# Down projection of 192 rows as 128 rows and paired 64-row tails, with a later start of most normalisations

### What does this kernel compute?

```python
x = x + tanh(g_xattn[0]) * xattn0(layernorm(x), ctx)   # q, k, v projections; softmax(q k^T) v, for each of 8 batches
x = x + tanh(g_ffn[0]) * ffn0(layernorm(x))
x = x + tanh(g_xattn[1]) * xattn1(layernorm(x), ctx, mask)
x = x + tanh(g_ffn[1]) * ffn1(layernorm(x))

def ffn0(x):                       # 2048 tokens x 512
    combine = route(x)             # softmax over 32 experts, top 8, the last 4 rerouted by similarity
    for e in range(32):            # gate_up_proj[e]: 384 x 512, down_proj[e]: 512 x 192
        g, u = split(x @ gate_up_proj[e].T)          # 192 columns each
        y = y + silu(g) * u @ down_proj[e].T * combine[:, e]
    return y
```

### What was edited?

The down projection of the first mixture is split into the first 128 rows (`down_first`) and the other 64 rows, which are done for two tiles at a time (`down_rest`), one on the array's rows 0 to 63 and one on rows 64 to 127. The second one's weights are copied to partitions 64 to 127 by ScalarE (`copy_tail`). VectorE scales outputs in pairs, from four banks instead of two, and GpSimd issues gathers and scatters in pairs. Each expert's down weights come in three DMAs.

At the start, the context and two small inputs are issued from ScalarE's queue and the projections of the context come first; only two batches are normalised before the first softmax, the others in the loop. In the second mixture, the waits for the shared expert's outputs stand before the third tile on TensorE and before the first output on VectorE.

```diff
...
             for q, (lo, hi) in enumerate(PARTS):
                 sp.dma_start(X[:, lo:hi, :], x_v[:, lo:hi, :]).then_inc(x_in[q], 16)
                 if q == 0:
-                    sp.dma_start(gain_in[:], gains.to_broadcast([P, 4])).then_inc(w_in, 16)
                     sp.dma_start(W[:], w_qkv).then_inc(w_in, 16)
-                    sp.dma_start(WB[:], b_qkv).then_inc(w_in, 16)
-                    sp.dma_start(C, context(0)).then_inc(ctx_in, 16)
             sp.dma_start(gate0_sb[:], gate0).then_inc(routing_in, 16)
             sp.dma_start(gate1_sb[:], gate1).then_inc(routing_in, 16)
             sp.wait_ge(const_ok, 4)
                     (M0["up_load_a"], M0["up_load_b"])[b], 16)
             def load_down0(e, b):
-                sp.dma_start(wdn[0:FH, b:b + 1, :, :], w_down[bass.ds(e, 1), :, :, :].rearrange("e p k l -> p e k l")).then_inc(
-                    (M0["down_load_a"], M0["down_load_b"])[b], 16)
+                rows = w_down[bass.ds(e, 1), :, :, :].rearrange("e p k l -> p e k l")
+                over = P - FH
+                for dst, src in ((wdn[0:FH, b:b + 1, 0, :], rows[:, :, 0, :]),
+                                 (wdn[FH:P, b:b + 1, 0, :], rows[0:over, :, 1, :]),
+                                 (wdn[0:FT, b:b + 1, 1, :], rows[over:FH, :, 1, :])):
+                    sp.dma_start(dst, src).then_inc((M0["down_load_a"], M0["down_load_b"])[b], 16)
...
+                if pairs:
+                    for b in range(4):
+                        take(b, b + 1)
+                    add(0, 1, None, None)
+                    add(1, 2, None, 16)
+                    with pool.Fori(1, quads - 1) as i:
+                        for b in (0, 2):
+                            for k in range(2):
+                                take(b + k, at(i, 4, b + k + 1))
+                            for k in range(2):
+                                add((b - 2) % 4 + k, at(i, 4, b + k - 1), at(i, 32, 8 * b - 16), earlier_experts(i * 4 + b + k - 2))
+                    for b in range(6):
+                        add((b + 2) % 4, quads * 4 + (b - 5), quads * 32 + (b // 2 * 16 - 48), earlier_experts(quads * 4 + (b - 6)))
+                    return
...
+            act.dma_start(C, ctx[bass.ds(0, 1), :, :].rearrange("a (j p) l -> p (a j) l", p=P)).then_inc(ctx_in, 16)
+            act.dma_start(WB[:], b_qkv).then_inc(w_in, 16)
+            act.dma_start(gain_in[:], gains.to_broadcast([P, 4])).then_inc(w_in, 16)
             act.wait_ge(const_ok, 2)
+            act.activation(negmax4[:, 0:1], eps_t[:], ACT.Sqrt)
...
-            project(0)
+            project(0, (2, 3, 0, 1))
...
                     act.activation(gi[b][:], lst_i[m][:, bass.ds(ahead, 1)], ACT.Copy).then_inc(M["gi_ok"], 1)
+            def copy_tail(g, n):
+                e = act.value_load(tab[0][0:1, bass.ds(g, 1)], min_val=0, max_val=E0 - 1)
+                act.wait_ge(M0["down_weights"], e + 1)
+                if not isinstance(n, int):
+                    act.wait_ge(M0["down_mm"], n * 2 - 1)
+                act.activation(wtail[FT:P, :].rearrange("p (a l) -> p a l", a=1), wdn[0:FT, bass.ds(e % 2, 1), 1, :],
+                               ACT.Copy).then_inc(M0["tail_ok"], 1)
...
+                        copy_tail(1, 1)
                 with act.Fori(1, quads - 1) as i:
                     for b in range(4):
                         hidden(at(i, 4, b))
                         take_rows(M, m, at(i, 4, b + 1), b, i * 4 + b + 4)
+                        if m == 0 and b % 2 == 0:
+                            copy_tail(i * 4 + (b - 1), at(i, 2, b // 2))
...
+            def down_first(b, n, e, wd):
+                pe.wait_ge(M0["down_weights"], e + 1)
+                pe.wait_ge(M0["ht_ready"], n)
+                if not isinstance(n, int):
+                    pe.wait_ge(M0["y_ready"], n - 2)
+                pe.matmul(bank[3 + b][:], hT[:, 2 * (b % 2), :], wd, start=True, stop=False)
+            def down_rest(b, wds):
+                for k, (rows, wd) in enumerate(zip((slice(0, FT), slice(FT, P)), wds)):
+                    pe.matmul(bank[3 + b + k][:], hT[rows, 2 * k + 1, :], wd, start=False, stop=True,
+                              tile_position=(k * FT, 0)).then_inc(M0["down_mm"], 1)
+            def hidden_transposes0(n, odd):
+                pe.wait_ge(M0["hm_ready"], n)
+                for k, lo in enumerate((0, FT if odd else P)):
+                    mm = pe.transpose(bank[2][:, k * P:(k + 1) * P], hm[:, lo:lo + P], ident[:])
+                mm.then_inc(M0["ht_mm"], 1)
...
-                def tile(b, g, n, e):
+                def first(b, g, e):
+                    down_first(b, g + 1, e, wd[:, bass.ds((e % 2), 1), 0, :])
+                def rest(b, n, e):
+                    pe.wait_ge(M0["tail_ok"], n)
+                    down_rest(b, [wd[0:FT, bass.ds((e % 2), 1), 1, :], wtail[FT:P, :]])
+                def tile(b, g, n, e, half=None):
                     tr(b, n)
+                    if m == 0:
+                        first((b - 2) % 4, g - 2, e[b - 2])
+                        if b % 2:
+                            rest((b - 3) % 4, half, e[b - 3])
+                        e[b] = expert_of(g)
+                        hidden_transposes0(g, not b % 2)
+                        up(g, e[b])
+                        return
                     down(M, b % 2, g - 1, size, e[b - 2], lambda k: place(wd, e[b - 2], k))
                     e[b] = expert_of(g)
...
             shared_down(3)
             pe.wait_ge(table_ok[1], 1)
-            pe.wait_ge(MS["scaled"], T)
-            experts(M1, 1, w1_sb, w2_sb, F1, P, G1)
+            experts(M1, 1, w1_sb, w2_sb, F1, P, G1, lambda: pe.wait_ge(MS["scaled"], T))
...
+            def norm0(n):
+                for j in range(TB):
+                    norm(0, XL[:, bass.ds(n * TB + j, 1), :], n * TB + j, xl_ready)
             for n, parts in ((1, range(1)), (2, range(1, len(PARTS)))):
                 lo, hi = PARTS[parts[0]][0], PARTS[parts[-1]][1]
                 moments(0, lo, hi)
                 inverse(0, lo, hi, n)
                 dve.wait_ge(mv_ok[0], hi)
-                for t in range(lo, hi):
-                    norm(0, XL[:, t:t + 1, :], t, xl_ready)
+                norm0(n - 1)
...
             softmax(0)
-            with dve.Fori(0, NB - 1) as i:
+            def next_batch(i, ahead):
                 attn_out(i)
+                if ahead:
+                    norm0(i + 2)
                 outputs(i)
                 softmax(i + 1)
                 for d in range(TB):
                     row_stats(1, i, d, dve_attn1, at(i, 6, 6 + 5 + d))
+            with dve.Fori(0, NB - 2) as i:
+                next_batch(i, True)
+            next_batch(NB - 2, False)
             attn_out(NB - 1)
...
+            def hidden_out0(n, b):
+                dve.wait_ge(M0["ht_mm"], n)
+                dve.tensor_copy(hT[:, 2 * (b % 2):2 * (b % 2) + 2, :],
+                                bank[2][:, 0:2 * P].rearrange("p (k q) -> p k q", k=2)).then_inc(M0["ht_ready"], 1)
...
-                        weights((b + 1) % 4, e[b + 1], ahead)
+                        weights((b + 1) % 4, e[b + 1], ahead, g if not isinstance(g, int) or g > 2 else None)
+                    if m == 0:
+                        hidden_out0(g + 1, b)
+                        if b % 2 == 0 and not first:
+                            for k in range(2):
+                                y(g + (k - 2), (b - 2 + k) % 4, e.get(b + k - 2), free)
+                        return
                     hidden_out(M, g + 1, size)
                     if not first:
+                        if free is None:
+                            for s in outputs_gone:
+                                dve.wait_ge(s, 16 * T // 2)
                         y(g - 1, (b - 1) % 4, e[b - 1], free)
...
             def weighted0(g, b, ed):
-                dve.tensor_scalar(Y[b][:], bank[3 + b % 2][:], cw[:, b:b + 1], None, ALU.mult).then_inc(M0["y_ready"], 1)
+                dve.tensor_scalar(Y[b][:], bank[3 + b][:], cw[:, b:b + 1], None, ALU.mult).then_inc(M0["y_ready"], 1)
...
             dve.wait_ge(biases_in, 32)
             dve.wait_ge(lists_ok, 2)
-            for b in range(2):
-                dve.wait_ge(out_stored[b], 16 * T // 2)
-            experts(M1, 1, G1, P, middle1, weighted1, E1, True)
...
```

More of the change, by code:

```diff
@@ L26 @@
 FH = F0 // 2
+FT = F0 - P
 THRESHOLD = 0.5
@@ L171, in flamingo_kernel @@
         wup = wbuf[:, 0:2 * KC * 2 * F0].rearrange("p (b c f) -> p b c f", b=2, c=KC)
+        wtail = sb("wtail", [P, L])
         wdn = wbuf[:, 2 * KC * 2 * F0:].rearrange("p (b k l) -> p b k l", b=2, k=2)
@@ L267, in flamingo_kernel @@
         ct_in = [sem(f"ct_in{b}") for b in range(2)]
-        x3_in = [sem(f"x3_in{q}") for q in range(len(PARTS))]
         (normed2_ok, xnT4_mm, xnT4_ok, scores4_mm, masked4_ok, max4_ok, exp4_ok, attnT4_mm, attnT4_ok, rsum4_ok, readout4_mm, dve4) = (
@@ L280, in flamingo_kernel @@
```

(73 more changed lines are left out.)

### Where does the old version spend its time?

One profiled execution on the slowest core, in us unless ns is written; L12 is line 12 of the kernel. 1 busy time (PEld: TensorE's weight loads), 2 busy tenths in 40 slices (PEclk: granted clock), 3 DMA queues, 4 the chain that ended last, 5 costly groups with the idle time before them and its releaser, 6 DMA issues.

```text
span 1198.6 us, 15913 instructions
## 1 busy us (share of the span) xinstructions
PE 1059.0 (88%) x3775; PEld 594.0 (50%) x3777; DVE 516.0 (43%) x1320; ACT 287.6 (24%) x636; POOL 409.8 (34%) x320
## 2 busy tenths in 40 slices
PE   6699999883197999999999999949989999899996
PEld 3355555441043555555555555536633444566663
DVE  5733444569962333333333333336651230344443
ACT  3122232231042222222222222224332221222221
POOL 2600000010001555555555555444260114355563
PEclk9799999996556999999999999969999999999998
DMA  9011001040001777888787777663222123477673
GB/s 292 1 43 62 35 35 35 18 158 1 9 0 44 168 178 187 185 189 213 166 208 183 189 165 188 145 238 106 88 106 105 38 106 128 95 163 160 135 146 56
DMA packets 60987, 142.75 MB, mean 119 GB/s; under 512 B 14871, under 2 KB 14999, under 8 KB 60448
## 3 DMA queue, kind: packets, MB, share of 16 engines
q0 software_dynamic: 25984, 51.56, 23.5%
q1 hardware_dynamic: 34976, 90.88, 22.2%
HBM read 105.63 MB, written 47.51 MB: 128 GB/s over the span
## 4 chain that ended last, share of the span: by engine, by line
PE 79%; DVE 10%; DMA 4%; issue 3%; ACT 2%; DVEq 1%; POOL 0%; SPq 0%; POOLq 0%; ACTq 0%
PE bank L1008 21%; PE bank L979 15%; PE bank L828 5%; PE bank L856 5%; PE bank L1111 5%; PE bank L1101 5%; PE bank L812 4%; PE bank L793 4%; PE bank L961 3%; PE bank L1054 3%; PE bank L1072 2%; PE bank L801 2%; PE bank L985 2%; PE bank L876 2%; DVE XL L1159 1%
## 5 line engine op out<-in xcount | busy, mean ns | idle before, releaser
L1008 PE MATMUL bank<-wbuf,XE 128*128 x640 | 221.9, 490 | 1.2 <-ACT XE L686 1.0
L979 PE MATMUL bank<-wbuf,hT 96*128 x320 | 150.7, 593 | 0.7 <-issue 0.7
L1008 PEld LDWEIGHTS bank<-wbuf,XE 128*128 128x128 f32 x640 | 116.2, 192 | 66.4 <-issue 3.6
L1407 DVE COPY hT<-bank 96x256 f32<-96x256 f32 (+1 forms) x116 | 48.8, 421 | 122.0 <-PE bank L985 122.0
L708 ACT ACTIVATE sg<-bank 128x192 f32<-128x192 f32 x80 | 26.5, 331 | 306.4 <-PE bank L1008 306.4
L513 POOL DMA_INDIRECT x_d<-Y,si x40 | 63.5, 1588 | 93.9 <-DVE Y L1465 48.1
L1462 DVE TENSOR_TENSOR hm<-bank,sg 128x192 f32<-128x192 f32 x80 | 28.6, 358 | 151.1 <-ACT sg L708 151.1
L513 POOL DMA_INDIRECT x_d<-XL,si x40 | 63.5, 1587 | 80.2 <-DMA x_d<-Y,si 30.8
L686 ACT ACTIVATE XE<-bank 128x512 f32<-128x512 f32 x116 | 68.8, 593 | 22.3 <-PE bank L856 13.9
L979 PEld LDWEIGHTS bank<-wbuf,hT 96*128 96x128 f32 x320 | 54.4, 190 | 39.7 <-issue 39.4
L1008 PE MATMUL bank<-cbuf,XE 128*128 x288 | 70.4, 388 | 2.4 <-ACT XE L686 2.4
(11 more groups left out here) (231 smaller groups left out, 1567.1 us busy)
## 6 DMA issues: line engine op xcount, KB each, us to landing
wbuf<-w_up SPq DMA_DIRECT2D x32, 768.0 KB, 4.8
wbuf<-w_down SPq DMA_DIRECT2D x32, 384.0 KB, 5.4
cbuf<-w SPq DMA_DIRECT2D x16, 512.0 KB, 4.9
qkv<-ctx SPq DMA_DIRECT2D x8, 512.0 KB, 3.6
x_d<-X SPq DMA_DIRECT2D x8, 512.0 KB, 2.8
rows_d<-XL SPq DMA_DIRECT2D x4, 1024.0 KB, 6.1
cbuf<-ctx_t SPq DMA_DIRECT2D x8, 512.0 KB, 4.1
cbuf<-ctx SPq DMA_DIRECT2D x8, 512.0 KB, 3.5
```

The costliest lines, as they stand in the source:

```text
L979: mm = pe.matmul(bank[3 + b][:], hT[0:size, k, :], wd(k), start=(k == 0), stop=(k == 1))
L1008: mm = pe.matmul(bank[1][:, 0:width], XE[:, c, :], place(wu, e, c), start=(c == 0), stop=(c == KC - 1))
```

### What were the times without the change?

| what | value |
|---|---|
| median of three runs | 1203.97 us |
| profiled execution, its span | 1200.32 us, 1198.6 us |
| busy: PE, DVE, ACT, POOL | 1059.0, 516.0, 287.6, 409.8 us |
| chain that ended last | PE 79%, DVE 10%, DMA 4%, issue 3% |
| down projections, L979 on wbuf (96 rows) | 150.7 us in 320 instructions |
| stretch 430 to 720 us: PE busy | all of it, at a granted clock of 1.00 |

### What did the forecast say?

The prediction took TensorE to bind the first mixture and VectorE's 14 normalisations the start. Its terms summed as 1204 - 13 - 3 - 15 = 1173 us, range 1154 to 1190.

### Faster or slower?

The kernel now needs 1.4% less time.

The changed kernel takes 1187.2 us (median of four runs, 1185.01 to 1192.61) against 1203.96 us: a ratio of 0.9858, 95% interval [0.9815, 0.9902]. That is a gain of 1.4%, clear of the noise but less than the 2% from which a kernel counts as faster here. The profiled executions have spans of 1183.3 and 1198.6 us, 15.3 us apart.

| stretch | before | after | difference |
|---|---|---|---|
| start to the lists of the first mixture | 371.26 us | 357.32 us | -13.94 us |
| first mixture, to the third layer's first transposes | 422.67 us | 423.90 us | +1.23 us |
| from there to the end | 404.67 us | 402.08 us | -2.59 us |

A forecast was written before the change was run, and what follows sets the result against it.

The forecast's parts named there:

- 13 us from the start: Program start: 12 of 14 normalisations leave VectorE's row before the first softmax maximum, 12 x 1.08 = 13 us off the path.
- 3 us from the second mixture: Second mixture: its first tile no longer waits 3.00 us for the shared expert's last outputs, about 3 us.
- 15 us from the first mixture: First mixture: overlapping tails of the down projection give 17 us over 40 pairs, of which 15 us are kept.
- the third term: The first mixture's 15 us, from the overlap of the two 64-row tails of each pair on TensorE.
- The likeliest case: First mixture's tails: second tail's first instruction lies over the first tail's second; a pair takes 7 x 0.43, 17 us gained.
- the forecast's third case: First mixture's tails on TensorE overlap wholly; a pair takes 6 x 0.43, 34 us gained.
- its case for the other side: First mixture: no overlap, array switches cost two slots of 0.43 us a pair, 34 us, scatters on path: 1222 us; slower 0.03.
- GpSimd's paired scatters: First mixture: scatters issued in pairs, a new expert's waiting 2.78 us for the one before; reason to keep 15 of 17 us.
- ScalarE's tail copies and VectorE's paired outputs: First mixture: both were said to fit into the idle time of their engines; no size given.

### Why was the prediction right in sum, and where it was not?

**The total came out inside the range, by terms that were partly wrong.** 1173 us was forecast as 13 us from the start, 3 us from the second mixture and 15 us from the first mixture; 1187.2 us was measured. The first two terms held and the third was nil. That the time still lies inside 1154 to 1190 us is owed to the width of the range, as 1204 - 13 - 3 = 1188 us is what is left without the third term. Faster had a chance of 0.93; the gain of 1.4% falls short of the 2% that count as faster, so that the outcome is "the same", which had 0.04.

**The main cause of the measured gain is the start of the program, not the new down projection.** Fourteen normalisations in a row had stood ahead of the first softmax; two stand there now, the first maximum starts at 25.88 instead of 40.55 us, and the first mixture's lists are ready 13.94 us earlier. The forecast was 12 x 1.08 = 13 us for the twelve that left the row. The new order of inputs and projections at the start brought nothing up to there: TensorE's scores of the first batch start at 23.96 us, before at 23.90. What comes earlier is VectorE's softmax behind them, so that the first batch's product with the values starts at 39.44 instead of 53.62 us. With only the start and the second mixture's waits changed and the first mixture left as before, the kernel took 1186.83 us (ratio 0.9875, against 0.9858 for the whole change).

**The second mixture's waits: forecast 3 us, measured 2.59 us** for all that lies behind the first mixture. (In the four other kernels of this case that have this change and leave nothing out, the stretch is 1.5 to 2.9 us shorter than before.) Before, the chain of waits had 3.00 us without work between the shared expert and the first tile's transposes, and 1021.61 - 1016.95 = 4.66 us to its up projection; after, that up projection starts 1006.59 - 1003.92 = 2.67 us behind the shared expert, released through ScalarE, GpSimd and the queue engine. So the wait for the shared expert's last outputs did not go, as forecast; it moved to the up projection, where 2.25 us of it are left:

```profile
1003.95 0.70 ACT Y L803
...
1004.71 1.27 POOL Y L582
...
1006.59 2.67 PE bank L1066 x8
```

(the chain of after, 995 to 1012 us).

**The step that failed is the mixture's 15 us, and it failed in three sizes.**

1. *The overlap of the tails was undersized.* The likeliest case had the second tail's first instruction over the first tail's second, three slots of 0.43 us for a pair instead of four, 17 us in all, of which 15 were kept. The trace shows both tails starting together in both slots, two slots: 34 us, the forecast's third case. With both tails on the same rows of the array the pair took 10.26 instead of 9.41 us, so the overlap is worth 0.85 us, two slots. The Trainium skill, "TensorEngine Tiling (Array Packing)", section Key Properties, states that different tiles can execute weight loads and matmuls in parallel; by that the trace agrees, with starts 0.01 us apart.
2. *The price of splitting the array had no term in the likeliest case.* With one matmul over the full height in the tails' place the pair took 9.06 us, with the split 9.41: 0.35 us a pair, 14 us over 40 pairs. The kernel with both tails on the same rows shows the same price: 10.26 us for its pair, 0.34 more than the 9.92 of before with as many slots. The forecast named such a price in its case for the other side, as 0.86 us a pair. The Trainium skill, in the same section of "TensorEngine Tiling (Array Packing)", says that a change of the tiling mode drains TensorE. The trace agrees so far as weight loads, which otherwise run ahead, here wait: on both sides of the tails the weight queue shows 0.76 us idle (TensorE's weight loads of after, 608 to 611 us).

```profile
609.54 0.18 PEld L1031 LDWEIGHTS bank<-wbuf,hT 64*128 64x128 f32 x1 [0.76 <-issue]
...
610.60 0.20 PEld L1037 LDWEIGHTS bank<-ident,hm 128*128 128x128 f32 x2 [0.76 <-issue]
```

3. *What a faster TensorE runs into was sought at the wrong engine.* 34 - 14 = 20 us were left, and 19.3 us went into seven places where up weights were announced too late. That is the sum of what the tiles there took above 5.31 or 4.10 us: 14.1 us of waiting, 3.9 us because the up projection behind two of the stops took 4.54 instead of 2.58 us (the granted clock was 0.53 in 528 to 530 us, behind one of them, and 1.00 right after), and 1.3 us because it took 2.84 behind the five others. The forecast had looked at GpSimd's paired scatters and kept 2 us for them; within the mixture TensorE never waited for a gather, but for the very first, or for the outputs. The two lines of after below are the longest stop (idle and releaser in brackets) and the window behind it, with the busy times of the engines and then the granted clock, 0.53:

```profile
525.99 4.54 PE L1066 MATMUL bank<-wbuf,XE 128*128 x8 [2.61 <-SPq L356]
...
528.00:530.00 2.00, 2.00 (x4) 1.00 (x3) 0.00 (x0) 0.00 (x0) 0.00 (x0) 0.53 0.59 130
```

**The cause of the stops is the order of waits in one DMA queue engine.** For each expert it issued the up load, waited for the earlier expert's tails, issued three down loads (1.6 us where before one took 0.33), waited for the up load, announced it, waited for the down load, and only then went on to the next expert. An expert has 2.5 tiles on average, and all seven stops fall behind an expert of two. An up load was issued up to 10.4 us after the expert whose weights it replaces had ended on TensorE; before the change it was up to 4.4 us. Three runs settle this. With the announcement alone moved ahead the waits behind the three issues went, but others took their place, behind up loads that were issued late because the queue engine stood at the landing of a down load (13.3 us in all, 1188.49 us). With the next up load also issued before the wait for the down load's landing, no wait for up weights was left and the time was 1173.25 us. With the down loads left out of the loop it was 1170.54 us, and the mixture kept its full 20.4 us. Bandwidth, landing times and scatters are thereby excluded as the main cause of these stops: the second of these kernels moves the same bytes (142.76 MB). How much of the row came from three DMAs instead of one, and how much from the later end of paired tails, was not taken apart; in the five stops the issues are 1.6 of the 1.9 us between the tails and the announcement.

**What the forecast had right without a number:** ScalarE's tail copies and VectorE's paired outputs did fit. With the down loads left out, and no stop left, TensorE kept 5.31 and 4.10 us over all pairs. Some of GpSimd's cost did show, at the end of the mixture: TensorE's wait for the third layer's first rows is 16.6 us instead of 14.8, and the chain there runs through the last scatters one after the other. With the queue engine's waits reordered and the stops gone that wait was 21.6 us in the profiled execution, and its chain ran through scatters from 600 us on; with the down loads left out it was 17.3 us. So the forecast was right that GpSimd's scatters could come onto the path, though the stops hid it here. Whether the pairing of the scatters is the reason was not tested.

### What carries over to other kernels?

Before a tile on a busy engine is made shorter, write down the row of waits of the queue that feeds it, for the shortest stretch it has to cover (here an expert of two tiles, 9.41 us), and compare that with the new tile time: a prefetch loop that was just in time becomes the limit, and the gain comes back as waits. In such a loop, issue the next load ahead of every wait that it doesn't need, and change the whole row at once; moving a single announcement only moved the stops. Where the array is split for two half-height matmuls, count two slots saved and one price of 0.35 us for going there and back: here 0.86 - 0.35 = 0.51 us a pair.

### What was not expected of the hardware?

- Two 64-row f32 matmuls on the two halves of the array overlapped in both of their instructions: 1.06 us from the first tail to the transposes behind, against 1.91 us with both on the same half.
- Fourteen normalisations took 1.08 us each (15.14 us) while GpSimd ran its additions over the same tiles from 26.20 us on; the two of after, ending about as GpSimd starts at 25.39 us, took 0.50 us each. This case's runs don't isolate the cause.
- A stop of 2.6 us and one of 1.7 us were each followed by an up projection of some 4.54 us, almost twice its 2.58. Behind the first of them, after 2.61 us without a matmul, the granted clock was 0.53 in 528 to 530 us, near the lower of its two levels (1.2 of 2.4 GHz), and 1.00 in the 2 us behind; so a wait can cost about twice its length. The five other stops, 1.7 to 2.2 us long, had no such echo.
